# A graph network with routed experts on one core: where the routing bias is added

## The chip, the core and the metric

One NeuronCore of a Trainium2 chip runs the whole program in one launch. The metric is device time in microseconds (us), from the first to the last instruction and what lies around them. Engines are named as in the profile: PE (TensorE, its weight loads PEld), DVE (VectorE), ACT (ScalarE), POOL (GpSimd), SP (SyncE, which only issues DMAs here). Times within the run are counted from the start of the span.

## What is computed

The input is 3125 nodes of 128 features and a sorted list of 103125 edges. The features are normalised (layernorm, then ReLU) and go through a small network of three layers; its output is added to the input. Cut to what matters:

```
h = x @ W_in + b_in
for l in range(3):
    agg = segment_sum(h[src], dst) / deg
    logits = concat([h, agg]) @ router_W[l] + router_b[l]      # 8 experts
    gates, idx = softmax over the top 2 of the logits
    moe = gates-weighted sum of the two chosen experts of agg  # 4 weak, 4 strong
    conf = sigmoid(h @ conf_W[l] + conf_b[l])
    h = h + conf * moe
out = h @ W_out + b_out
```

The kernel makes `conf` a ninth column of the routing weights and of the bias, so a row of logits has nine numbers.

## The kernel before

The nodes are 25 blocks of 128 rows. Nothing is scheduled by a planner: each engine has its own hand-written stream of instructions, and the streams meet at semaphores. `hold` is a wait on a semaphore and an increment of another one that nobody reads. There are five kinds of stage, one after the other.

- **Opening stage** (to about 104 us). For each block PE transposes the normalised rows (L665), projects them with W_in (L673), transposes the result `h_new` (L142) and multiplies it with the upper half of the routing weights (L149). The loop is written so that one turn does L665 of block b, L673 of block b-1, L142 of block b-2 and the logits of block b-3. DVE adds the input bias (L563) and splits `h_new` in an upper and a lower part (L122, L124). ACT copies the transposed block (L130) and the nine logits of every row (L135) out of PSUM, into `hT` and `h_logits`.
- **Edge stage** (to about 480 us). One-hot matrices of the edges are built on DVE and ACT and multiplied on PE (L696), which gives the adjacency matrix; it goes to DRAM. DVE makes keys of the edges (from L572) as soon as they are in; POOL works on them (L411 to L418), and PE turns them (L703).
- **Stage A** of a layer: 25 blocks of `adjacency @ h` on PE (L1678), the mean of the neighbours on DVE (L1454, L1456), its transpose (L1650) and its product with the lower half of the routing weights on PE (L1658). DVE adds this to `h_logits` (L1463), picks the two experts, and POOL scatters the rows.
- **Stage B**: the experts, in units of 256 rows.
- **Stage C**, after layers 0 and 1: for each block DVE adds the parts of h (L962) and the experts' results that SP and POOL have fetched (L943, L952) into `h_new` (L967). ACT makes the upper part (L1413), DVE the lower one (L1619). PE transposes the block (L142) and makes the logits of the block before it for the next layer (L149, L152). ACT copies `hT` (L130) and then the logits of the block before (L135). The DVE loop has four blocks a turn, those of PE and ACT two. `join` lets all engines meet at the end. A last stage like it projects to the output and has no logits.

The part that matters is `logits_of_block`. Two products of 128 rows accumulate the logits in PSUM, and a third one of a single row, `ones_row` (1x128 ones) with `route_b_sb` (1x9), adds the bias; its end sets the semaphore `hl_done`, on which ACT's copy L135 waits. It is called for 25 blocks in the opening stage and for 25 in each of the two stages C, 75 times in all.

Of the kernel before, what the change touches and what calls it, by code (L numbers as in the profile page):

```python
# [25 lines left out]
F32 = mybir.dt.float32  # L26
# [6 lines left out]
ALU = mybir.AluOpType  # L33
AX = mybir.AxisListType

P = 128
# [3 lines left out]
def gnn_program(nc, x, edges, dst, w_in, b_in, route_w, route_b, pieces, weak_b, b1, b2, w_out, b_out, out):  # L40
    N, IN = x.shape
    E = edges.shape[0]
    LAYERS, _, KR, NE1 = route_w.shape
    NE = NE1 - 1
    NWEAK = weak_b.shape[1]
    NSTRONG = NE - NWEAK
    WQ = pieces.shape[1]
    KH = KR // 2
# [3 lines left out]
    NB = (N + P - 1) // P  # L52
# [26 lines left out]
    with ExitStack() as ctx:  # L79
        def sb(name, shape, dt, c=ctx):  # L80
            return c.enter_context(nc.sbuf_tensor(name, list(shape), dt))

        def sem(name):
            return ctx.enter_context(nc.semaphore(name))
# [4 lines left out]
        h_logits = sb("h_logits", [P, NB, NE1], F32)  # L89
        rdeg = sb("rdeg", [P, NB], F32)  # L90
        route_sb = sb("route_sb", [P, LAYERS, KR, NE1], F32)
        route_b_sb = sb("route_b_sb", [1, LAYERS, NE1], F32)
        identf = sb("identf", [P, P], F32)
        onesb = sb("onesb", [P, P], BF16)
        before_b = sb("before_b", [P, P], BF16)
        ones_row = sb("ones_row", [1, P], F32)
        expert_no = sb("expert_no", [P, NE], F32)
        region_0 = sb("region_0", [P, NE], F32)
        slow_flag = sb("slow_flag", [1, 1], I32)
# [1 line left out]
        hT = sb("hT", [P, 2, KH, P], F32)  # L101
        bank = [ctx.enter_context(nc.psum_tensor(f"bank{i}", [P, 512], F32)) for i in range(8)]
# [3 lines left out]
        def hold(eng, s, value):  # L106
            eng.wait_ge(s, value)
            eng.sem_inc(held, 1)  # L108
# [7 lines left out]
        hl_done = sem("hl_done")  # L116
        hl_kept = sem("hl_kept")
# [27 lines left out]
        def logits_of_block(pe, n, u, layer):  # L145
            pe.wait_ge(hT_ready, n + 3)
            hold(pe, hl_kept, n + 1)
            for k in range(KH):
                nc.tensor.matmul(bank[4 + u][:, 0:NE1], hT[:, u, k, :],  # L149
                                 route_sb[:, bass.ds(layer, 1), k, :].rearrange("p o e -> p (o e)"),  # L150
                                 start=(k == 0), stop=False)
            nc.tensor.matmul(bank[4 + u][:, 0:NE1], ones_row[:],  # L152
                             route_b_sb[:, bass.ds(layer, 1)].rearrange("p o e -> p (o e)"), start=False, stop=True
                             ).then_inc(hl_done, 1)

# [1 line left out]
        with ExitStack() as c1:  # L159
# [61 lines left out]
            s_wait = sem("s_wait")  # L221
# [42 lines left out]
            def _(sp):  # L264
# [6 lines left out]
                sp.dma_start(w_in_sb[:], w_in).then_inc(s_wait, 16)  # L271
                sp.dma_start(b_in_sb[:], b_in.rearrange("(o f) -> o f", o=1).to_broadcast([P, H])).then_inc(s_wait, 16)
                sp.dma_start(route_sb[:], route_w.rearrange("l p k e -> p l k e")).then_inc(s_wait, 16)
                sp.dma_start(route_b_sb[:], route_b.rearrange("(o l) e -> o l e", o=1)).then_inc(s_wait, 16)


                sp.wait_ge(start_ready, 1)
# [56 lines left out]
            def _(pool):  # L334
# [3 lines left out]
                nc.gpsimd.memset(identf[:], 0.0)  # L338
                nc.gpsimd.memset(onesb[:], 1.0)
                nc.gpsimd.memset(before_b[:], 1.0)  # L340
                nc.gpsimd.memset(ones_row[:], 1.0)
                nc.gpsimd.memset(ones1[:], 1.0)
                nc.gpsimd.memset(epsc[:], EPS)
                nc.gpsimd.memset(piece[:], 0.0)
# [304 lines left out]
            def _(pe):  # L649
# [27 lines left out]
                for b in range(NB + 3):  # L677
                    if b < NB:
                        transpose_x(b)
                    if 1 <= b < NB + 1:  # L680
                        project(b - 1)
                    if 2 <= b < NB + 2:
                        transpose_block(pe, b - 2, b % 2)
                    if b >= 3:
                        logits_of_block(pe, b - 3, (b - 3) % 2, 0)
# [291 lines left out]
        with ExitStack() as c2:  # L977
# [103 lines left out]
            def before_layer(eng):  # L1081

                _, (units, strong, loads, stores) = nc.values_load_multi_w_load_instructions(
                    plan[0:1, NE:NE + 4], engines=[eng.engine], min_val=0, max_val=LAYERS * UNITS)
                return units, strong, loads, stores

            def counts_of(eng, l):

                hold(eng, plan_ready, l + 1)
                _, counts = nc.values_load_multi_w_load_instructions(  # L1090
                    plan[0:1, 0:NE], engines=[eng.engine], min_val=1, max_val=REGION // TOK)
                return counts
# [334 lines left out]
            def _(dve):  # L1427
# [9 lines left out]
                def phase_a(l):  # L1437
                    nc.vector.tensor_copy(next_slot[:], region_0[:])
                    nc.vector.tensor_copy(plan[:, NE:NE + 4], before_f[:])
                    dve.drain()  # L1440

                    def weights(u, q):
# [171 lines left out]
                def phase_c(l):  # L1614
# [18 lines left out]
                    lower(NB - 1, 0)  # L1633

                layers(phase_a, phase_b, phase_c, dve)

            @block.tensor
            def _(pe):
# [120 lines left out]
                def phase_c(l):  # L1759
                    def step(b, u):  # L1760
                        n = NB * (l + 1) + b
                        transpose_block(pe, n, u)
                        logits_of_block(pe, n - 1, 1 - u, l + 1)

                    transpose_block(pe, NB * (l + 1), 0)
                    with pe.Fori(0, TRIPS) as i:
                        for k in range(2):
                            step(2 * i + 1 + k, 1 - k)
                    logits_of_block(pe, NB * (l + 2) - 1, 0, l + 1)
# [141 lines left out]
```

## Time and profile before

| | |
|---|---|
| median of 3 runs | 1755.94 us (1751.59 to 1756.0) |
| the profiled execution | 1755.95 us, span 1754.3 us |
| PE, matmuls | 1358.4 us busy, 77% of the span |
| DVE | 1003.4 us, 57% |
| ACT | 871.5 us, 50% |
| POOL | 517.6 us, 30% |
| mean granted TensorE clock | 0.868 |

The profiled execution has the time of the median. No engine is busy throughout, and the stages follow each other with little overlap, so each stage is read by itself. "Idle before" an instruction is told with its releaser, the one that ended the wait; "issue" means that the engine waited for nothing that the profile shows.

### The profile page before, as it was taken

The page shows a single profiled execution, that of the slowest core. Times are in us where ns is not written, and L with a number is a line of the kernel's source. Part 1 is how long each engine was busy: PE and PEld are TensorE (multiplying, and loading weights), DVE is VectorE, ACT ScalarE, POOL GpSimd, SP SyncE. Part 2 cuts the span into 40 slices and gives each one's busy share as a digit, 9 for nine tenths or more (in the row PEclk, how much of TensorE's full clock was granted, in tenths as well). Part 3 has the DMA queues.
Part 4 walks back from the last instruction along what each step waited for, and adds up shares of the span by engine and source line. Part 5 has one row for each costly group of instructions (what it writes and reads, how often), then busy time and mean ns, then how long its engine had stood idle before and what let it go on. Part 6 is the DMA issues. An engine that isn't in the chain of part 4 may idle for free. (4 is left out here: it accounts for less than half of the span.)

```text
span 1754.3 us, 43309 instructions
## 1 busy us (share of the span) xinstructions
PE 1358.4 (77%) x7959; PEld 1058.7 (60%) x7959; DVE 1003.4 (57%) x4120; ACT 871.5 (50%) x1963; POOL 517.6 (30%) x675
## 2 busy tenths in 40 slices
PE   3986877868669994699479998369589999369926
PEld 2853333333357773599467776359577777359924
DVE  6466777767626664566344666456453666456634
ACT  1255665646546761366236665236445766136601
POOL 6231212110022322533331233253331323253322
PEclk9998898989879997899659999798857999799955
DMA  2005554535646651422545563343454655242255
GB/s 63 5 4 141 141 141 130 146 100 149 191 163 200 205 183 58 121 88 80 129 87 179 193 209 127 82 137 90 121 115 138 209 195 171 68 142 81 83 122 113
DMA packets 140458, 223.70 MB, mean 128 GB/s; under 512 B 32585, under 2 KB 107361, under 8 KB 140362
## 3 DMA queue, kind: packets, MB, share of 16 engines
q1 hardware_dynamic: 108378, 167.00, 32.5%
q0 software_dynamic: 31984, 55.64, 11.6%
q8 instruction: 33, 0.54, 0.1%
q14 instruction: 63, 0.52, 0.1%
HBM read 130.47 MB, written 94.08 MB: 128 GB/s over the span
## 5 line engine op out<-in xcount | busy, mean ns | idle before, releaser
L1678 PE MATMUL bank<-h_parts,shared 128*128 128x512 f32 x1875 | 485.7, 407 | 28.2 <-ACT shared L1306 28.2
L1678 PEld LDWEIGHTS bank<-h_parts,shared 128*128 128x128 f32 x1875 | 341.6, 191 | 92.1 <-issue 28.4
L696 PE MATMUL bank<-oh_m,oh_s 128*128 128x400 f16 x980 | 214.5, 353 | 79.3 <-DVE oh_m L595 67.2
L595 DVE TENSOR_SCALAR oh_m<-iota_m,key_m 128x400 f16<-128x400 f16 x980 | 245.3, 321 | 50.8 <-PE bank L696 43.8
L1281 POOL DMA_INDIRECT token_results<-stage,dest x180 | 180.0, 1000 | 306.4 <-DVE stage L1582 141.8
L1262 POOL DMA_INDIRECT slot_inputs<-phase_buffer,slot_now x150 | 150.5, 1003 | 383.6 <-DVEq L1506 270.9
L1306 ACT ACTIVATE shared<-at_in_sb 128x640 fp32r<-128x640 f16 x375 | 242.6, 725 | 3.5 <-issue 1.6
L696 PEld LDWEIGHTS bank<-oh_m,oh_s 128*128 128x128 f16 x980 | 86.9, 100 | 190.5 <-issue 151.4
L477 ACT ACTIVATE piece<-bank 128x400 f16<-128x400 f32 x196 | 99.0, 505 | 138.7 <-PE bank L696 136.4
L1705 PE MATMUL bank<-identf,hT 128*128 128x128 f32 x360 | 69.4, 296 | 123.4 <-ACT hT L1376 73.3
L490 ACT ACTIVATE oh_s<-bank 128x512 f16<-128x512 f32 x250 | 143.4, 597 | 2.5 <-PE bank L710 2.2
L142 PE MATMUL bank<-identf,h_new 128*128 128x128 f32 x200 | 66.4, 436 | 95.1 <-DVE h_new L967 84.4
L1567 DVE TENSOR_TENSOR stage<-bank,bias 128x256 f32 x174 | 71.1, 421 | 100.0 <-PE bank L1719 52.4
L1705 PEld LDWEIGHTS bank<-identf,hT 128*128 128x128 f32 x360 | 43.0, 149 | 133.5 <-issue 133.5
L1369 ACT ACTIVATE shared<-bank 128x256 fp32r<-128x256 f32 x180 | 64.6, 386 | 101.4 <-PE bank L1705 79.1
L1729 PE MATMUL bank<-shared,w_hi 128*128 128x256 f32 x608 | 110.7, 284 | 5.2 <-DVE shared L1562 5.2
L1320 ACT ACTIVATE phase_buffer<-bank 128x256 f32<-128x256 f32 x75 | 28.9, 385 | 169.3 <-PE bank L1650 169.3
L1747 PE MATMUL bank<-w_hi,shared 128*128 128x256 f32 x608 | 112.4, 285 | 0.0
L1393 ACT ACTIVATE phase_buffer<-bank,b_sb 128x256 f32<-128x256 f32 x152 | 72.6, 478 | 67.0 <-PE bank L1729 66.5
L1719 PE MATMUL bank<-w_hi,shared 128*128 128x256 f32 x392 | 105.2, 331 | 0.0
L1376 ACT ACTIVATE hT<-phase_buffer 128x512 f32 (+1 forms) x93 | 58.7, 632 | 87.7 <-DMA phase_buffer<-slot_inputs 56.2
L142 PEld LDWEIGHTS bank<-identf,h_new 128*128 128x128 f32 x200 | 35.6, 214 | 108.9 <-DVE h_new L967 89.3
(198 smaller groups left out, 2527.4 us busy)
## 6 DMA issues: line engine op xcount, KB each, us to landing
at_in_sb<-at_scratch SPq DMA_DIRECT2D x75, 800.0 KB, 4.7
slot_inputs<-fill SPq DMA_DIRECT2D x24, 1161.0 KB, 9.1
phase_buffer<-slot_inputs SPq DMA_DIRECT2D x96, 258.0 KB, 2.8
at_scratch<-piece SPq DMA_DIRECT2D x25, 800.0 KB, 3.5
stage<-in_pieces SPq DMA_DIRECT2D x60, 256.0 KB
phase_buffer<-token_results SPq DMA_DIRECT2D x48, 128.0 KB, 2.5
phase_buffer<-token_results POOLq DMA_DIRECT2D x48, 128.0 KB, 3.2
y_got<-token_results SPq DMA_DIRECT2D x24, 128.0 KB, 2.5
```

The costliest lines, as they stand in the source:

```text
L142: last = nc.tensor.transpose(bank[6 + u][:, k * P:(k + 1) * P], h_new[:, u, k * P:(k + 1) * P], identf[:])
L490: nc.scalar.activation(oh_s[:, half, GRP * g:GRP * (g + 1)].rearrange("p c n -> p (c n)"), bank[6 + g % 2][:], ACT.Relu).then_inc(hot_s_re ...
L595: last = nc.vector.tensor_scalar(oh_m[:, gi % 2, c], iota_m[:], key_m[:, par, s:s + 1], None, ALU.is_equal)
L696: last = nc.tensor.matmul(bank[gi % 4][:, 0:MW], oh_s[:, half, gi * CH + c], oh_m[:, gi % 2, c], start=(c == 0), stop=(c == CH - 1))
L1262: nc.gpsimd.indirect_dma_start(out=slot_x[:], out_offset=bass.IndirectOffsetOnAxis(ap=slot_now[0:rows, v % 2, k:k + 1], axis=0), in_=agg_o ...
L1281: nc.gpsimd.indirect_dma_start(out=results[:], out_offset=bass.IndirectOffsetOnAxis(ap=dest[:, p, s:s + 1], axis=0), in_=y_sb[:, p, s], in ...
L1306: last = nc.scalar.activation(at_r[:, u].rearrange("p s d -> p (s d)")[:, cols], at[:, cols], ACT.Copy)
L1678: last = nc.tensor.matmul(bank[u][:, 0:2 * H], at_r[:, slot, s, :], h_parts[:, s].rearrange("p k f -> p (k f)"), start=(a + s == 0), stop= ...
L1705: last = nc.tensor.transpose(bank[x_bank[s]][:, k * P:(k + 1) * P], x_now[:, s, k * P:(k + 1) * P], identf[:])
L1719: last = nc.tensor.matmul(bank[3 + s][:, 0:H], a[:, k, s], w[:, e, k * H:(k + 1) * H], start=(j == 0), stop=(j == 5))
L1729: last = nc.tensor.matmul(bank[unit_bank[f]][:, 0:TOK], w[:, NWEAK + KH * (e - NWEAK) + k, f * P:(f + 1) * P], a[:, k].rearrange("p s n -> ...
L1747: last = nc.tensor.matmul(bank[3 + s][:, 0:H], a[:, f, s * P:(s + 1) * P], w[:, q, cols], start=(f + j == 0), stop=(f == KF - 1 and j == 2))
```

## The change

The one-row product of each block goes. Its two sister products keep their places, and the second of them now ends the group in PSUM and sets `hl_done`. The bias is loaded to all 128 partitions, and at the head of stage A of each layer DVE adds it to the logits of all 25 blocks at once, 225 numbers a partition. The tile of ones and its memset go.

```diff
-        route_b_sb = sb("route_b_sb", [1, LAYERS, NE1], F32)
+        route_b_sb = sb("route_b_sb", [P, LAYERS, NE1], F32)
...
-        ones_row = sb("ones_row", [1, P], F32)
...
             for k in range(KH):
-                nc.tensor.matmul(bank[4 + u][:, 0:NE1], hT[:, u, k, :],
-                                 route_sb[:, bass.ds(layer, 1), k, :].rearrange("p o e -> p (o e)"),
-                                 start=(k == 0), stop=False)
-            nc.tensor.matmul(bank[4 + u][:, 0:NE1], ones_row[:],
-                             route_b_sb[:, bass.ds(layer, 1)].rearrange("p o e -> p (o e)"), start=False, stop=True
-                             ).then_inc(hl_done, 1)
+                last = nc.tensor.matmul(bank[4 + u][:, 0:NE1], hT[:, u, k, :],
+                                        route_sb[:, bass.ds(layer, 1), k, :].rearrange("p o e -> p (o e)"),
+                                        start=(k == 0), stop=(k == KH - 1))
+            last.then_inc(hl_done, 1)
...
-                sp.dma_start(route_b_sb[:], route_b.rearrange("(o l) e -> o l e", o=1)).then_inc(s_wait, 16)
+                sp.dma_start(route_b_sb[:], route_b.rearrange("(o l) e -> o l e", o=1).to_broadcast([P, LAYERS, NE1])
+                             ).then_inc(s_wait, 16)
...
-                nc.gpsimd.memset(ones_row[:], 1.0)
...
                 def phase_a(l):
                     nc.vector.tensor_copy(next_slot[:], region_0[:])
                     nc.vector.tensor_copy(plan[:, NE:NE + 4], before_f[:])
+                    hold(dve, hl_kept, NB * (l + 1) + 2)
+                    nc.vector.tensor_tensor(h_logits[:], h_logits[:],
+                                            route_b_sb[:, bass.ds(l, 1)].to_broadcast([P, NB, NE1]), ALU.add)
                     dve.drain()
```

On PE, one turn of the opening stage (from its middle) reads before:

```order
L142 MATMUL bank<-identf,h_new 128x128 x2
L149 MATMUL bank<-route_sb,hT 128x9 x2
L152 MATMUL bank<-route_b_sb,ones_row 128x9
L665 MATMUL bank<-identf,x_all 128x128
L673 MATMUL bank<-w_in_sb,h 128x256
```

The row of L152 is gone after the change, here and in stage C; the rest stands as it did.

On DVE, the head of stage A, up to the first use of the logits, after the change (its lines have other numbers there: L1435 is L1438 of before, L1436 is L1439, and L1454 to L1463 are the same):

```order
L1435 COPY next_slot<-region 128x8
L1436 CAST plan<-before_f 1x4
L106 ISA
L1438 ISA
L1438 TENSOR_TENSOR h_logits<-h_logits,route_b_sb 128x225
L106 ISA
L106 REGISTER_ALU
L1454 TENSOR_SCALAR phase_buffer<-bank,rdeg 128x256
L1456 SCALAR_TENSOR_TENSOR phase_buffer<-bank,rdeg,phase_buffer 128x256
L1463 TENSOR_TENSOR lg<-bank,h_logits 128x9
```

The addition and the wait ahead of it stand before the mean of block 0 (L1454), which they delay if DVE has no time to spare there.

## Rows read from the trace of the kernel before

**Rows 1.** Busy time by window: window, its length, PE, PEld, DVE, ACT, POOL, PEclk, DMA, GB/s

```profile
50.00:90.00 40.00, 40.00 (x155) 35.28 (x155) 16.10 (x42) 11.71 (x42) 7.83 (x15) 1.00 0.07 5
857.00:912.00 55.00, 44.04 (x187) 40.20 (x188) 30.17 (x73) 22.51 (x72) 18.21 (x22) 0.50 0.55 103
```

**Rows 2.** Single lines, weight loads: count, duration ns min/median/max, first and last start

```profile
L152 PEld LDWEIGHTS bank<-route_b_sb,ones_row x150: 283/306/328, 34.5 to 1326.9; 1*128 1x128 f32 x150
...
L142 PEld LDWEIGHTS bank<-identf,h_new x200: 179/224/230, 31.7 to 1748.7; 128*128 128x128 f32 x100
...
L1650 PEld LDWEIGHTS bank<-identf,phase_buffer x150: 137/140/224, 507.2 to 1497.3; 128*128 128x128 f32 x150
```

**Rows 3.** Timeline of PE's weight loads, opening stage: start, duration, engine, line

```profile
51.80 0.50 PEld L152 LDWEIGHTS bank<-route_b_sb,ones_row 1*128 1x128 f32 x2
52.32 0.18 PEld L665 LDWEIGHTS bank<-identf,x_all 128*128 128x128 f32 x1
...
98.08 0.50 PEld L673 LDWEIGHTS bank<-w_in_sb,h 128*128 128x128 f32 x2
```

**Rows 4.** Timeline, 37 to 48 us, of POOL, DVE and PE

```profile
37.89 8.74 POOL L402 TENSOR_TENSOR near<-own,coef 128x5120 f16<-128x5120 f32 x1
...
39.80 6.98 DVE L122 CAST h_parts<-h_new 128x256 fp32r<-128x256 f32 x1
...
47.67 0.69 PE L142 MATMUL bank<-identf,h_new 128*128 128x128 f32 x2 [2.70 <-DVE h_new L563]
```

**Rows 5.** Groups by line, 48 to 100 us: count, busy us, mean ns, idle before

```profile
L152 PE MATMUL bank<-route_b_sb,ones_row 1*128 1x9 f32 x36 | 10.7, 368 | 0.0
```

**Rows 6.** Timeline, 101 to 106 us, end of the opening stage

```profile
101.88 0.69 POOL L411 CAST key_k<-src_k 128x40 f32<-128x40 int32 x4 [35.30 <-DVEq L584]
...
103.58 0.59 PE L152 MATMUL bank<-route_b_sb,ones_row 1*128 1x9 f32 x2
105.72 0.66 PE L703 MATMUL bank<-identf,key_k 128*120 128x128 f32 x2 [1.55 <-POOLq L419]
```

**Rows 7.** Timeline, two blocks of the first stage C, DVE and ACT

```profile
860.31 0.42 DVE L962 TENSOR_TENSOR h_new<-h_parts 128x256 f32 x1 [0.53 <-issue]
860.65 0.42 DVE L1619 TENSOR_TENSOR h_parts<-h_new,h_parts 128x256 f32 x1
...
861.92 0.18 ACT L135 ACTIVATE h_logits<-bank 128x9 f32 x1 [0.87 <-PE bank L152]
...
862.20 0.42 DVE L962 TENSOR_TENSOR h_new<-h_parts 128x256 f32 x1 [0.52 <-issue]
862.80 0.43 DVE L1619 TENSOR_TENSOR h_parts<-h_new,h_parts 128x256 f32 x1 [0.17 <-ACT h_parts L1413]
```

**Rows 8.** Waits in the first stage C: total us, times, longest

```profile
PE bank L142 <- DVE h_new L967: 28.5, 19, 17.8
...
DVE h_new L967 <- DMA phase_buffer<-token_results: 13.3, 3, 11.2
...
DVE h_parts L1619 <- ACT h_parts L1413: 1.6, 7, 0.5
```

**Rows 9.** Timeline, end of the first stage C, PE

```profile
913.11 0.59 PE L152 MATMUL bank<-route_b_sb,ones_row 1*128 x2
...
914.58 0.59 PE L152 MATMUL bank<-route_b_sb,ones_row 1*128 x2
```

**Rows 10.** Timeline, heads of stage A of layer 0 and layer 1

```profile
507.26 0.66 PE L1650 MATMUL bank<-identf,phase_buffer 128*128 128x128 f32 x2 [5.25 <-DVE phase_buffer L1456]
...
931.36 0.48 DVE L1454 TENSOR_SCALAR phase_buffer<-bank,rdeg 128x256 f32<-128x256 f32 x1 [10.69 <-PE bank L1678]
```

**Rows 11.** Timeline of the start: issue of the bias, first transposes on PE

```profile
8.82 0.34 SPq L274 DMA_DIRECT2D route_b_sb<-in_route_b  x1
...
20.91 0.69 PE L665 MATMUL bank<-identf,x_all 128*128 128x128 f32 x2 [1.58 <-issue]
```

**Rows 12.** Waits of DVE in the edge stage

```profile
DVE src_hi L572 <- DMA ed<-in_edges: 42.4, 10, 4.9
```

## The prediction

> **What bounds the kernel now.** The one-row products run in three places only, the opening stage and the two stages C, so I read those stages and the points where the next stage starts, not the shares of the whole span.
>
> First the busy time by window [rows 1]. From 50 to 90 us PE has work for 40.00 of 40.00 us while DVE has 16.10 and ACT 11.71: PE paces the opening stage, and the two engines it feeds have room. In stage C PE is busy 44.04 of 55 us and no engine is full, so a chain over several engines paces it. Next, the level of PE's clock, because it sets what a product costs. The clock column gives 1.00 for the opening stage and 0.50 for stage C [rows 1], but a load for L142, which runs in those two kinds of stage and the last one alone, has a median of 224 ns and never more than 230, while the same load in stage A (L1650), where the clock is high, takes 140 [rows 2]. The opening stage therefore runs at the 1.2 GHz level whatever the column says. The one-row product has two weight loads of 306 ns each, partly overlapped [rows 2]; one row is not cheap.
>
> The timeline gives what it takes from PE: loads of L152 begin at 51.80, those of the next product at 52.32, **0.52 us** with no gap on PE [rows 3].
>
> **The sum, part by part.**
>
> *Opening stage.* A POOL operation of 8.74 us holds a DVE cast for 6.98 us, and PE then waits 2.70 us, until 47.67 [rows 4]. The four products before that point save nothing: PE would only wait some 2 us longer for the same DVE instruction. From 48 to 100 us there are 36 matmul records of L152, two a block, so 18 blocks, with no idle time before them [rows 5], and PE's row without a wait is unbroken up to the last projection, L673 at 98.08 [rows 3]. That one releases DVE's last block, then the keys, then POOL at 101.88, then PE at 105.72 [rows 6]. The last three products come after L673; PE ends them at 103.58 + 0.59 = 104.17 and waits 1.55 us for POOL, so they are worth nothing. The term is 18 x 0.52 = **-9.4 us**. Its bounds: with all 21 products after 47.67 on the path, 10.9; if ACT or DVE became the pace at half of the gain, 4.7. I take 9.4, because both are under half busy. What follows, the edge stage, starts from DVE's keys and I carry the shift through it unchanged.
>
> *Stage C, the body.* PE waits here for DVE's L967 before 19 of 25 blocks [rows 8], so PE's own 0.52 us is mostly slack. But ACT copies the logits in order: L135 waits for the one-row product until 861.92, its L1413 comes after it, and DVE's L1619 waits for L1413 [rows 7]. Where it does not wait, L1619 starts 860.65 - 860.31 = 0.34 us after L962; where it does, 862.80 - 862.20 = 0.60 [rows 7]. That is 0.26 us, and it occurs in two of the four blocks of a turn, though the profile names ACT in 7 of them only [rows 8]. ACT's copy comes 0.5 us earlier after the change, more than the 0.26 to be recovered, so the wait goes entirely and DVE's own sequence is the pace. The last blocks are paced by DMA: L967 waits for it three times [rows 8], 11.2 us before the first block and 2.1 us in all before the last two, and the transfers of those two go back to block 19. Up to there 9 blocks have the long form: with 0.24 us each (the later ones of a pair read a little less than 0.26), **-2.2 us** a stage. Bounds: nothing, if the fetch of results holds the stage; 19 x 0.52 = 9.9 us, if PE held every block. I take 2.2, since 19 waits of PE speak against the upper bound, and since DMA is named at the head and the end alone.
>
> *Stage C, the end.* After the last L967 the rest is on PE: two one-row products, at 913.11 and 914.58, with the last logits between them [rows 9]; then ACT's copy and the meeting of all engines. The second saves 0.52, the first a little less, since the last transposed block is ready only about when the first one's place comes free: **-1.0 us** a stage. Bounds 0.5 and 1.04.
>
> *The added operation.* An addition of 128x256 takes 0.42 us [rows 7]; 225 numbers are 0.37 of it in proportion. With the wait ahead of it I take 0.5. Bounds: 0.2, if most of it fits into the pause in which DVE drains anyway, and 0.8, if the wait costs as much again. In layer 1, and in layer 2 likewise, DVE waits 10.69 us for PE's first block [rows 10], which covers it; if that cover were gone it would cost the same 0.5 a layer. In layer 0 there is none: PE waits 5.25 us for DVE's mean of block 0 [rows 10]. So **+0.5 us**, once. By the Trainium skill's "SBUF — State Buffer" (Who interferes with whom), an addition with both inputs in SBUF can have to wait for a GpSimd operation that reads there, as the cast does above (6.98 us); POOL only issues DMAs then, so the sum would be the same or larger by one such issue.
>
> *The rest.* The bias now arrives as 128 short rows instead of one. It is asked for at 8.82 and PE, which waits for it ahead of the blocks, starts on them at 20.91 [rows 11], after DVE has normalised them; 12 us are enough for 14 KB, so it costs nothing, and if it were late, everything would move by its lateness. The memset on POOL saves nothing for the same reason.
>
> The sum is -9.4 - 2 x (2.2 + 1.0) + 0.5 = -15.3 us. Against the profiled execution, 1755.95 us, this gives **1740.7 us**; the median of the runs shown, 1755.94, is the same number.
>
> One rule would change the first term. The Trainium skill, "TensorE: Matmul & The Clock Gate" (What's actually happening), has the clock rise to 2.4 GHz once PE has been busy for a while. By that rule the opening stage, with PE busy throughout, should run at the upper level, and a smaller cost of the one-row product would be left to save. The trace does not agree up to 100 us: the loads read 224 ns, not 140.
>
> **The rivals.**
>
> *A. Stage C is held by something else* (chance 0.14). If the ring of four result buffers (SP's fetch, POOL's adding fetch) is as slow as DVE, L967 just waits for DMA instead of L1619 for ACT. For it: DMA already sets the last two blocks. Against: only three DMA waits in 25 blocks. Time: 1755.95 - 9.4 - 2.0 + 0.5 = 1745.1.
>
> *B. The clock in the opening stage changes level* (0.04). If PE's load in that stage without the small products lets the clock rise, or it is high in other executions, the product is worth only 140/224 of 0.52, 0.32 us, and the first term is 5.8: about 1744.2. (If the rest of the stage sped up as well, it would be less than that.)
>
> *C. PE paces stage C after all* (0.03). Then 2 x 9.9 instead of 2 x 2.2: 1725.3. Against it stand the 19 waits.
>
> *D. The shift is swallowed* (0.06). The edge stage could be held by its transfers rather than by its start. Then 9.4 vanishes, and together with A only 1.5 us is left: 1754.5, no change. Against: the transfers of this stage are asked for by its own progress.
>
> *E. The edge stage gets slower* (0.03). DVE waits 10 times, 42.4 us in all, for edges to land behind large stores and clears [rows 12]. If the earlier start put each fetch further behind a store, by 2.5 us each, 25 us would come on top: 1765.7, slower. It decides from (15.3 + 5.3) / 10 = 2.1 us a wait. Against: fetches and stores are issued by the same queue in the same order, only earlier.
>
> That the change does not do what it says is hardly possible: the rows of L152 are gone from PE's order.
>
> **How the numbers follow.** The forecast has 0.70. A measurement of this kernel tells about 0.3%, 5.3 us, from no change. Faster by more than that are the forecast, A, B and C, 0.91, which I take as 0.90; within it D and a remainder, 0.07; slower E, 0.03. The range must hold the forecast with its bounds (1.5 us more in the opening stage, some 2 us more in each stage C) and A and B on the other side, and the runs themselves spread over 4.4 us: 1733 to 1748.
>
> **What would show it.** In the changed profile, 0.52 us less lies between one block and the next in the opening stage (PE still without idle), PE's wait before 47.67 is some 2 us longer, POOL's L411 first starts near 92.5 instead of 101.88 and PE's L703 near 96.3 instead of 105.72. In stage C L1619 never waits for ACT up to block 20, a turn of four blocks is 0.5 us shorter, and PE still waits for L967. The new addition takes about 0.4 us three times, and only in layer 0 is the mean behind it later. The forecast is wrong if L967 begins to wait for DMA in the body of stage C, if the opening stage shows new waits of PE for ACT or DVE, or if the edge stage is longer than before by more than 2 us.

## The result, and the profile after

The changed kernel takes **1728.25 us** (median of 4 runs, 1722.23 to 1731.36) against 1754.0 us of the kernel before (4 runs, 1751.59 to 1756.0, the three of the table ahead and one more): ratio 0.985, 95% interval [0.9814, 0.9885]. Run again beside other kernels it gave 1728.29 us and a ratio of 0.9856 [0.9826, 0.9885]. The forecast was 1740.7 us with a range from 1733 to 1748. The sign was right; the gain is 25.75 us, not 15.3, and the time is below the range.

The profiled execution took 1725.43 us (span 1723.8), 30.5 us less than the profiled one of before. Where that went, in us, by the starts of the same instructions in both traces (a stage A counts from DVE's L1438, now L1435, to its L1557, which follows the last block; a stage C from its first L967, now L964, to the start of the next stage A):

| stretch | before | after | difference |
|---|---|---|---|
| start to the first keys (first L572, now L569) | 100.57 | 74.60 | -25.97 |
| edge stage, and from there to stage A | 404.78 | 403.51 | -1.27 |
| stages A, three | 536.51 | 538.54 | +2.03 |
| stages B, three | 526.49 | 526.71 | +0.22 |
| stages C, two | 123.17 | 117.64 | -5.53 |
| last stage | 62.79 | 62.83 | +0.04 |

So 26.0 of 30.5 us come from the opening stage, where 9.4 were forecast.

**The opening stage.** Busy time by window of the trace after: window, its length, busy time of PE, PEld, DVE, ACT and POOL with their counts, granted clock of PE, DMA share, GB/s.

```profile
38.00:42.00 4.00, 2.34 (x18) 1.84 (x16) 3.91 (x2) 1.39 (x6) 4.00 (x1) 1.00 0.01 0
42.00:45.00 3.00, 0.00 (x0) 0.00 (x0) 3.00 (x1) 0.00 (x0) 3.00 (x1) 0.97 0.03 2
...
48.00:52.00 4.00, 4.00 (x18) 3.55 (x17) 2.61 (x7) 1.68 (x6) 1.87 (x4) 0.50 0.10 6
...
52.00:56.00 4.00, 4.00 (x21) 3.49 (x20) 2.29 (x6) 1.39 (x6) 2.07 (x4) 0.62 0.15 13
56.00:60.00 4.00, 4.00 (x35) 3.70 (x34) 3.44 (x10) 2.29 (x11) 1.64 (x3) 1.00 0.12 9
```

From 48 to 52 us there are 18 matmul records in 4 us at a granted clock of 0.50; from 56 to 60 there are 35 at 1.00. PE is busy all the time in both, so busy time alone says nothing; the count does. This time the clock column means what it says from 38 us on: the clock rose to 2.4 GHz at 38.0 us, fell at 44.8, during a wait of PE, and rose again at 55.1. The loads show the moment (timeline of PE's weight loads, after: start, duration):

```profile
51.70 0.23 PEld L141 LDWEIGHTS bank<-identf,h_new 128*128 128x128 f32 x1
...
52.34 0.98 PEld L148 LDWEIGHTS bank<-route_sb,hT 128*128 128x128 f32 x4
53.05 0.37 PEld L662 LDWEIGHTS bank<-identf,x_all 128*128 128x128 f32 x1
...
53.94 0.23 PEld L141 LDWEIGHTS bank<-identf,h_new 128*128 128x128 f32 x1
...
55.65 0.36 PEld L141 LDWEIGHTS bank<-identf,h_new 128*128 128x128 f32 x2
55.98 0.53 PEld L148 LDWEIGHTS bank<-route_sb,hT 128*128 128x128 f32 x4
...
56.81 0.36 PEld L141 LDWEIGHTS bank<-identf,h_new 128*128 128x128 f32 x2
```

Read two things here. A turn at the low level is 53.94 - 51.70 = 2.24 us. Before it was 2.86, from one load of a one-row product to the next (same view, before; the one between, at 51.80, is in [rows 3]):

```profile
48.94 0.50 PEld L152 LDWEIGHTS bank<-route_b_sb,ones_row 1*128 1x128 f32 x2
...
50.80 0.98 PEld L149 LDWEIGHTS bank<-route_sb,hT 128*128 128x128 f32 x4
...
54.66 0.50 PEld L152 LDWEIGHTS bank<-route_b_sb,ones_row 1*128 1x128 f32 x2
```

So the product cost **0.62 us, not 0.52**. Without it the next block's load (L662) starts 0.71 us after L148's first, where before L152 followed 1.00 after L149's first and the next load 0.52 later: 0.81 us less. Of this 0.19 us comes back, as the load of L141 now follows L662's 0.89 us later, and before L142's (at 53.02) followed L665's after 0.70. And a turn at the high level is 56.81 - 55.65 = **1.16 us**. From 55.87 to 72.64 us there are 14 turns, 1.20 us each on average: the later ones take 1.22, since loads of L141 then wait for DVE's `h_new` (1.5 us in all from 60 to 70 us, line shown with the experiments), and DVE is busy for 8.45 of those 10 us. At the high level DVE begins to set the pace.

The head of the stage, and its end (timelines of PE, POOL and DVE, after):

```profile
37.80 8.74 POOL L399 TENSOR_TENSOR near<-own,coef 128x5120 f16<-128x5120 f32 x1
...
38.47 8.22 DVE L121 CAST h_parts<-h_new 128x256 fp32r<-128x256 f32 x1
...
47.58 0.69 PE L141 MATMUL bank<-identf,h_new 128*128 128x128 f32 x2 [7.24 <-DVE h_new L560]
...
75.92 0.70 POOL L408 CAST key_k<-src_k 128x40 f32<-128x40 int32 x4 [9.39 <-DVEq L581]
...
79.76 0.66 PE L700 MATMUL bank<-identf,key_k 128*120 128x128 f32 x2 [4.21 <-POOLq L416]
```

PE resumes at 47.58, as before at 47.67 [rows 4]: what it saves ahead of that point is waited for, as forecast. The wait grew by more than forecast, as the clock was high from 38.0 us. POOL's first L408 is at 75.92 (101.88 before [rows 6]), PE's L700 at 79.76 (105.72).

**Stage C.** Waits from 830 to 885 us: engine, line, waited for, us in total, times, longest.

```profile
PE bank L141 <- DVE h_new L964: 37.3, 25, 17.5
...
DVE h_new L964 <- DMA phase_buffer<-token_results: 14.8, 7, 11.2
...
DVE h_parts L1619 <- ACT h_parts L1410: 0.8, 1, 0.8
```

L1619 waited for ACT 7 times [rows 8]; the one time left is the last block. L964 waits for DMA 7 times instead of 3; two of the four new waits are in the last four blocks, and the two in the body cost under 0.1 us each against a block of before. The first 21 of L964, before and after (single lines: count, duration, first and last start):

```profile
L967 DVE TENSOR_TENSOR h_new<-h_new,phase_buffer x21: 424/425/426, 856.7 to 901.7; 128x256 f32<-128x256 f32 x21
```

```profile
L964 DVE TENSOR_TENSOR h_new<-h_new,phase_buffer x21: 424/426/427, 830.0 to 872.5; 128x256 f32<-128x256 f32 x21
```

45.0 us became 42.5 (45.04 and 42.59 from the unrounded starts): 0.5 us for each four blocks.

The end of stage C, before and then after (timelines):

```profile
908.68 0.88 POOL L952 DMA_DIRECT2D phase_buffer<-token_results  x1 [3.69 <-DMA phase_buffer<-token_results]
...
911.36 0.42 DVE L967 TENSOR_TENSOR h_new<-h_new,phase_buffer 53x256 f32<-53x256 f32 x1 [1.08 <-DMA phase_buffer<-token_results]
...
915.30 0.18 ACT L135 ACTIVATE h_logits<-bank 128x9 f32<-128x9 f32 x1 [1.22 <-PE bank L152]
917.85 0.59 POOL L1250 DMA_DIRECT2D bias<-in_weak_b  x1 [8.29 <-issue]
```

```profile
879.39 0.88 POOL L949 DMA_DIRECT2D phase_buffer<-token_results  x1 [4.02 <-DMA phase_buffer<-token_results]
...
882.14 0.42 DVE L964 TENSOR_TENSOR h_new<-h_new,phase_buffer 53x256 f32<-53x256 f32 x1 [1.12 <-DMA phase_buffer<-token_results]
...
885.27 0.18 ACT L134 ACTIVATE h_logits<-bank 128x9 f32<-128x9 f32 x1 [0.94 <-PE bank L148]
888.56 0.59 POOL L1247 DMA_DIRECT2D bias<-in_weak_b  x1 [8.29 <-issue]
```

ACT's last copy comes 3.94 us after the last L967 before and 3.13 after the last L964 now, 0.81 sooner. But POOL's next instruction starts 9.17 us after its last adding fetch in both. Most of that is the `drain` with which POOL enters `join` (L924, now L921): its record is 7.89 to 7.92 us long in both stages C of both traces.

**The addition**, head of stage A of layer 0 (timeline, after):

```profile
478.11 0.17 DVE L1435 COPY next_slot<-region 128x8 f32<-128x8 f32 x1 [30.14 <-POOLq L1244]
...
478.49 0.40 DVE L1438 TENSOR_TENSOR h_logits<-h_logits,route_b_sb 128x225 f32<-128x225 f32 x1
479.36 0.48 DVE L1454 TENSOR_SCALAR phase_buffer<-bank,rdeg 128x256 f32<-128x256 f32 x1 [0.48 <-issue]
...
480.57 0.66 PE L1650 MATMUL bank<-identf,phase_buffer 128*128 128x128 f32 x2 [4.80 <-DVE phase_buffer L1456]
```

It takes 0.40 us (0.37 was the estimate) and the first mean starts 1.25 us after the head of the stage instead of 0.70.

### The profile page after: what moved, and what is told of

Its sections match the earlier page's. It is cut to its first block and busy times, and to the rows that moved or that the text cites. A ratio compares the mean times of both kernels' runs of the same rounds, so it can differ in the third digit from the quotient of the medians.

```text
span 1723.8 us, 42990 instructions
## 1 busy us (share of the span) xinstructions
PE 1301.5 (76%) x7809; PEld 1003.8 (58%) x7809; DVE 1004.4 (58%) x4123; ACT 871.3 (51%) x1963; POOL 517.6 (30%) x674
## 5 line engine op out<-in xcount | busy, mean ns | idle before, releaser
L141 PE MATMUL bank<-identf,h_new 128*128 128x128 f32 x200 | 62.6, 413 | 118.1 <-DVE h_new L964 102.8
L141 PEld LDWEIGHTS bank<-identf,h_new 128*128 128x128 f32 x200 | 31.8, 200 | 130.1 <-DVE h_new L964 108.5
```

## The experiments

Each of the twelve kernels ran beside the kernel before, on the same chip, and its ratio is to that: 1754.68 us (25 runs) for e1 to e4, 1755.35 (21) for e5 to e8, 1754.38 (23) for e9 to e12. "Keys" is the start of the first L572 in the profiled execution.

### Which part of the change gives the time

**e1_open_removed**: the kernel before without the product in the opening stage; layer 0's bias is added by DVE ahead of its wait for the zeroed results.

```
-  logits_of_block(pe, b - 3, (b - 3) % 2, 0)            # opening stage
+  logits_of_block(pe, b - 3, (b - 3) % 2, 0, False)     # no one-row product
+  hold(dve, hl_kept, NB + 2)
+  nc.vector.tensor_tensor(h_logits[:], h_logits[:], route_b_sb[:, 0:1].to_broadcast([P, NB, NE1]), ALU.add)
   dve.wait_ge(zeroed, 1)
```

> One-row products removed in the opening stage only (DVE adds layer 0's bias before stage A, in idle time); stage C as before. Theory (the missing products let TensorE's clock rise in the opening stage): the granted clock rises before 60 us, PE's key transposes first start near 80 instead of 105.7, and the time is 25 to 27 us under before, 1728. Rival 1 (the high clock of the changed kernel's trace was chance, or came from something else): only 18 x 0.52 = 9.4 us come back, 1744.6, and the first key transposes are near 96.

Measured 1732.12 us, ratio 0.9876 [0.9844, 0.9908], keys at 75.70. **e2_stage_c_removed** is the other half: the product stays in the opening stage and is gone from the stages C; DVE adds a separate table `route_add` (zeros for layer 0) as in the change.

> One-row products kept in the opening stage, removed in the two stages C; the addition on DVE stands in all three stages A (it adds zeros in layer 0). Theory: the clock stays at its lower level up to about 115 us, the first key transposes stay near 105.7, each stage C is 3.2 us shorter, layer 0's stage A starts 0.5 us later: 5.9 us under before, 1748.1. Rival 1: a third of such runs or more shows the high clock in the opening stage too, and is 20 us faster.

Measured 1754.24 us, ratio 0.9996 [0.9985, 1.0007], keys at 99.89. So the opening stage alone brings nearly all of the gain. In e2 the stages C were 2.5 and 2.0 us shorter, but the stages A 6.4 us longer together: that was expected by neither theory, and e8 to e10 follow it.

### What lifts the clock in the opening stage

e5_changed_again is the changed kernel as it is.

> The changed kernel once more, as it is, beside the next three. The clock rises in the opening stage again (first key transposes before 82 us); 1722 to 1732 us, a spread of some 9 us, wider than the 7 us of before, because the moment of the rise differs from run to run.

Measured 1728.29 us, keys at 74.20. Four kernels change what PE does between two blocks.

**e3_full_rows**: before, with the bias product of 128 rows (a row of 1/128 each), in all stages.

```
-  ones_row = sb("ones_row", [1, P], F32)        # memset 1.0
+  ones_row = sb("ones_row", [P, P], F32)        # memset 1.0 / P
```

> As before, with the bias product of 128 rows (stationary 128x128 of 1/128, moving 128x9 with the bias in every row) in place of the one-row product: as many instructions, the same columns, only more rows of the array at work. Theory in its narrow form (the rows at work count for the clock): the clock rises in the opening stage, blocks take some 1.6 us there instead of 2.86, the first key transposes start near 85, and the time is 20 us under before, 1734. Rival 2 (what counts is that PE has less to do): the clock stays low, all as before, 1754.

**e4_open_half**: as e1, but the product stays in every second block of the opening stage.

> The one-row product kept for every second block of the opening stage and for all of stage C; DVE adds the bias to the other blocks of layer 0 before stage A. At the lower clock 9 products fewer on the path: 4.7 us, 1749. If half of them are few enough for the clock to rise, the first key transposes start before 90 and the time is 21 to 24 us under before, 1731. The theory leaves both open; which of them it is says how near to the edge the opening stage ran.

**e6_open_spaced**: the changed kernel, with PE waiting for ACT's copy of the logits after each block of the opening stage.

```
   last.then_inc(hl_done, 1)
+  if spaced: pe.wait_ge(hl_kept, n + 3)
```

> The changed kernel, but in the opening stage PE waits after each block's logits until ACT has copied them: the same products, with a pause of some 0.7 us a block, so that a block takes as long as it did with the one-row product (2.9 us). Theory 1 (the clock follows how densely the longer products come; the one-row product only took time from them): the clock stays low in the opening stage, first key transposes near 106, 1748. Theory 2 (the one-row products as such keep the clock down): it rises, blocks take about 1.9 us, 1737 or less.

**e7_open_more_work**: before, with one more product of 128x256 a block in the opening stage, whose result nothing reads.

```
   hold(pe, hl_kept, n + 1)
+  nc.tensor.matmul(bank[4 + u][:, H:2 * H], hT[:, u, 0, :], w_in_sb[:], start=True, stop=True)
```

> The kernel before with its one-row products, and one more product in each block of the opening stage (128 rows, 256 columns, its result is used by nobody). Theory 1: the long products now fill more of PE's time, the clock rises, a block takes about 2.0 us at the higher level instead of 2.86, and the kernel gets faster by adding work: about 1738. Theory 2: the one-row products are still there, the clock stays low, a block takes 0.9 us more, 1771.

| kernel | median us (runs) | ratio, interval | turn, us | keys |
|---|---|---|---|---|
| e3_full_rows | 1750.62 (10) | 0.9979 [0.9967, 0.9991] | 2.67 | 96.98 |
| e4_open_half | 1748.51 (10) | 0.9945 [0.9916, 0.9974] | 2.24 and 2.86 in turn | 94.61 |
| e6_open_spaced | 1749.85 (8) | 0.9971 [0.996, 0.9983] | 2.77 | 98.23 |
| e7_open_more_work | 1771.99 (4) | 1.01 [1.0085, 1.0116] | 3.71 | 115.65 |

The turns are read from PE's timelines; in e6 it shows the pause, 0.35 us for ACT, in each:

```profile
59.78 0.48 PE L664 MATMUL bank<-identf,x_all 128*128 128x128 f32 x1 [0.36 <-ACT h_logits L134]
...
62.55 0.48 PE L664 MATMUL bank<-identf,x_all 128*128 128x128 f32 x1 [0.35 <-ACT h_logits L134]
```

The windows from 60 to 70 us with the load of the transposes under each: first the changed kernel (L141), then e3 (L142), e6 (L141) and e7 (L142).

```profile
60.00:70.00 10.00, 10.00 (x76) 8.27 (x75) 8.45 (x25) 5.88 (x27) 3.30 (x6) 1.00 0.13 9
L141 PEld LDWEIGHTS bank<-identf,h_new 128*128 128x128 f32 x16 | 1.8, 141 | 1.7 <-DVE h_new L560 1.5
```

```profile
60.00:70.00 10.00, 10.00 (x42) 8.85 (x42) 4.14 (x11) 3.26 (x12) 3.27 (x6) 1.00 0.12 7
L142 PEld LDWEIGHTS bank<-identf,h_new 128*128 128x128 f32 x8 | 1.8, 230 | 1.1 <-issue 0.8
```

```profile
60.00:70.00 10.00, 8.94 (x35) 7.50 (x34) 3.89 (x11) 2.82 (x11) 2.87 (x6) 1.00 0.11 6
L141 PEld LDWEIGHTS bank<-identf,h_new 128*128 128x128 f32 x8 | 1.8, 230 | 1.1 <-issue 0.8
```

```profile
60.00:70.00 10.00, 10.00 (x38) 8.63 (x37) 2.46 (x8) 2.21 (x9) 3.19 (x6) 0.50 0.12 7
L142 PEld LDWEIGHTS bank<-identf,h_new 128*128 128x128 f32 x6 | 1.4, 230 | 0.9 <-issue 0.6
```

The mean load is 141 ns in the changed kernel and 230 in the other three, whether the clock column says 1.00 or 0.50: the column keeps 1.00 until the first change of the clock that the trace records, so a load's duration is the safer witness.

One more window of e7, ahead of the long POOL operation's end, where the kernel before has 15 matmul records in the same 4 us:

```profile
38.00:42.00 4.00, 4.00 (x28) 3.51 (x26) 3.60 (x2) 1.66 (x7) 4.00 (x1) 1.00 0.01 0
```

What follows. A bias product of full rows leaves the level low as well, so it is not that the product has only one row. A short pause of PE after each block keeps it low too (e6), although all one-row products are gone. Of e4's ten runs eight take 1746.7 to 1752.4 us and two 1730.04 and 1736.12; by their times these two look like the changed kernel, but the one profiled execution was a low one, so this is an inference. e7 has both answers in one trace: with more work the clock was high from about 35 us, which it was not in the kernel before, and after PE's wait for the cast it was low up to the end of the stage, with PE busy for 10.00 of 10.00 us. So neither "more work lifts it" nor "work without gaps lifts it" covers the seven kernels, and **what measure the chip takes stays open**. What is shown is the outcome from PE's wait on: with the product gone and no pause put in, the stage reached 2.4 GHz in all five traces (the changed kernel twice, e1, and e11 and e12 below, in e12 only at 71.8 us, near the end of the stage); with the product in all blocks or half of them, or with the pause, in none.

### What the addition costs, and where stage C's gain went

**e8_addition_only**: before, with DVE adding a table of zeros at the head of each stage A.

```
+  route_add = sb("route_add", [P, LAYERS, NE1], F32)
   identf = sb("identf", [P, P], F32)
```

> The kernel before with the addition on DVE at the head of each stage A, of a table of zeros, and nothing removed. My sum had +0.5 us, layer 0 alone: 1755.2. The run with the products removed in stage C alone came out 6 us over its sum, with every stage A 1.3 to 2.7 us longer; if the addition is what makes them so, this one is 4 to 6 us slower than before, 1760.

Measured 1759.06 us, ratio 1.0021 [1.0012, 1.003]: 3.7 us slower, with stages A longer by 2.3, 1.9 and 3.2 us. That is far more than an instruction of 0.40 us. But each block of stage A took some 0.05 us more (6.68 us instead of 6.63 on average in layer 1), from the first to the last, which an addition at the head can't do. e2 and e8 share a new tile of 108 bytes a partition, after which every later tile lies 108 bytes further. So both were run again with a tile of 512 bytes:

```
-  route_add = sb("route_add", [P, LAYERS, NE1], F32)
+  add_room = sb("add_room", [P, 128], F32)
+  route_add = add_room[:, 0:LAYERS * NE1].rearrange("p (l e) -> p l e", l=LAYERS)
```

> As e8_addition_only (the kernel before, with DVE adding a table of zeros to the logits at the head of each stage A), but the table of zeros lies in a tile of 512 bytes a partition instead of 108, so that the tensors declared after it keep their alignment. Theory 1, the 3.7 us of e8 were mostly the shifted addresses: the blocks of stage A take 6.63 us again as in the kernel before, not 6.68, stages A are longer by 0.5 to 1 us each, and the time is 1 to 2 us above the kernel before. Theory 2, the addition itself costs that much (its place ahead of the first mean changes how the stage runs): 3 to 4 us again, blocks of 6.68.

Measured 1755.44 us, ratio 1.0005 [0.9996, 1.0014]. The means of the 25 blocks of stage A of layer 0, in e8 and then in e9 (single lines: first and last start):

```profile
L1461 DVE SCALAR_TENSOR_TENSOR phase_buffer<-bank,rdeg,phase_buffer x25: 482/484/487, 508.2 to 670.5; 128x256 f32<-128x256 f32 x25
```

```profile
L1462 DVE SCALAR_TENSOR_TENSOR phase_buffer<-bank,rdeg,phase_buffer x25: 482/484/485, 508.0 to 669.2; 128x256 f32<-128x256 f32 x25
```

162.3 us became 161.2; before has 161.0. In layer 1 they span 160.4 us in e2 and e8 and 159.1 to 159.5 in the other twelve traces, so the shift of the tiles is what made the blocks longer. By the times, the addition itself costs 1.0 us of the whole, as theory 1 had it; the interval, -0.7 to +2.5, includes zero. The traces tell more. The three stages A together take 537.6 to 538.6 us (mean 538.1) in the six traces with the addition at their head and no tile of 108 bytes (after, e5, e6, e9, e10, e11), and 535.6 to 536.5 (mean 536.0) in the five without it there (before, e1, e3, e4, e7): 2.0 us more. A part of it is in layer 2, where the forecast took the addition as covered. The means of that stage's 25 blocks, before and then after (single lines):

```profile
L1456 DVE SCALAR_TENSOR_TENSOR phase_buffer<-bank,rdeg,phase_buffer x25: 482/484/485, 1338.6 to 1496.6; 128x256 f32<-128x256 f32 x25
```

```profile
L1456 DVE SCALAR_TENSOR_TENSOR phase_buffer<-bank,rdeg,phase_buffer x25: 483/484/485, 1305.6 to 1464.5; 128x256 f32<-128x256 f32 x25
```

158.0 us became 158.9 (158.8 to 158.9 in all six, 158.0 to 158.1 in the five): the fourth interval is 6.94 us instead of 6.57, and from there on every fourth is some 0.1 us longer, up to the 20th. Why is open.

> As e2_stage_c_removed (one-row products kept in the opening stage, gone from the stages C, bias of layers 1 and 2 added by DVE), with the table in a tile of 512 bytes a partition instead of 108. Theory 1, what the stages C saved in e2 (2.5 and 2.0 us in the traces) was given back by the shifted addresses: blocks of stage A of 6.63 us, stages C 2 to 3 us shorter each, and the whole 3 to 5 us below the kernel before. Theory 2, it is given back for the addition's own sake: the same as before again, within 1 us.

Measured 1750.95 us, ratio 0.9981 [0.997, 0.9991]: 3.4 us faster than before (expected 3 to 5) where e2 gained nothing. So what the stages C save does reach the end; in e2 the shifted tiles took it back.

The sizes of stage C come from all traces together: six with the one-row product there (before, e1, e4, e7, e8, e9) and seven without (after, e2, e5, e6, e10, e11, e12). Means in us, with minus without (in the second stage C the 0.41 comes from e10, e11 and e12, whose last four blocks took longest):

| part of stage C | first | second | forecast |
|---|---|---|---|
| first 20 intervals of L967 | 45.05 - 42.69 = 2.36 | 45.10 - 42.91 = 2.19 | 2.2 |
| last four | 8.88 - 9.41 = -0.53 | 8.94 - 9.62 = -0.68 | 0 |
| last L967 to stage A | 8.60 - 8.62 = -0.02 | 5.50 - 5.09 = 0.41 | 1.0 |
| sum | 1.81 | 1.91 | 3.2 |

### A version that beats both

In the profile after, POOL's one product of 8.74 us holds DVE's cast for 8.22 us, PE idles 7.24 us, up to 47.58, and the clock falls at 44.8, during that wait. **e11_near_in_pieces** cuts it:

```
-  nc.gpsimd.tensor_tensor(near[:], own[:]..., coef[:]..., ALU.mult)
+  for c in range(0, BC, 4):
+      nc.gpsimd.tensor_tensor(near[:, c:c + 4], own[:, c:c + 4]..., coef[:]..., ALU.mult)
```

> The changed kernel, with POOL's one multiplication of 128x5120 (8.7 us, which holds a DVE cast and with it PE for 7.24 us, during which the clock fell at 44.8 us) cut into ten of 128x512. Theory 1, this idle time of PE is what lets the clock fall: DVE's cast waits for one piece at most (under 1 us), PE's gap shrinks to under 2 us, the clock that rose at 38 us stays at the high level through most of the opening stage, and the keys come 8 to 14 us earlier than in the changed kernel: about 1716 to 1720 us. Theory 2, the clock level follows something else: only PE's gap goes, the blocks after it stay at 2.24 us for a while, and 3 to 6 us are saved, or nothing if the clock then stays low until 110 us (then about 1740).

Measured 1723.83 us (6 runs, 1712.88 to 1728.09), ratio 0.9821 [0.9794, 0.9848]. PE, DVE and POOL in its timeline:

```profile
39.38 0.44 PE L141 MATMUL bank<-identf,h_new 128*128 128x128 f32 x2 [0.44 <-DVE h_new L562]
...
41.61 0.44 PE L141 MATMUL bank<-identf,h_new 128*128 128x128 f32 x2 [0.85 <-DVE h_new L562]
...
43.83 0.69 PE L141 MATMUL bank<-identf,h_new 128*128 128x128 f32 x2 [0.20 <-DVE h_new L562]
```

```profile
40.12 1.10 DVE L123 TENSOR_TENSOR h_parts<-h_new,h_parts 128x256 fp32r<-128x256 f32 x1
```

```profile
37.56 11.23 POOL L401 TENSOR_TENSOR near<-own,coef 128x512 f16<-128x512 f32 x10
```

PE's one gap of 7.24 us became 0.44 + 0.85 + 0.20 us; DVE's operations beside a piece take up to 1.10 us instead of 0.42; POOL needs 11.23 us instead of 8.74. Keys at 67.85, 6.75 earlier. But the clock still falls (windows of e11):

```profile
38.00:42.00 4.00, 2.71 (x20) 1.91 (x20) 3.74 (x6) 1.39 (x6) 4.00 (x4) 1.00 0.03 0
42.00:45.00 3.00, 2.80 (x14) 2.08 (x13) 2.76 (x5) 1.18 (x4) 3.00 (x4) 0.53 0.00 0
```

From 42 to 45 us PE is busy for 2.80 of 3.00 us at 0.53 granted. So theory 1 holds for the gap and misses for the clock: the gap of 7.24 us is not needed for the fall. (e11 still has short waits ahead of it, 1.29 us in two.)

**e12_add_later** also puts the addition behind the first mean.

> As e11_near_in_pieces, and the addition of the bias stands behind the first mean of each stage A instead of ahead of it, where DVE waits for PE's logits of block 0. Theory 1, the addition cost stage A of layer 0 its 0.55 us because PE waits for that mean: 0.5 us less than e11_near_in_pieces in layer 0 and nothing in layers 1 and 2. Theory 2, the longer stages A come from how blocks of DVE and PE fall together later in the stage: a change of up to 1 us in either direction in any of the three.

Measured 1720.57 us (6 runs, 1716.68 to 1728.7), ratio 0.9806 [0.9792, 0.982], **about 8 us less than the changed kernel**: its interval lies below the [0.9826, 0.9885] of e5. That e12 is better than e11 is not shown, as their intervals overlap. In its trace the first mean of layer 0 is back at +0.70 us, but that stage A is no shorter (175.56 against 175.38), so theory 1 missed; the ones of layers 1 and 2 are 1.2 us shorter each, which speaks for theory 2. In layer 2 the means of the blocks span 158.0 us again, as without the addition: this one trace points to the addition's place ahead of the first mean as what costs there.

e11 and e12 have the same instructions up to the keys, and yet they read 67.85 and 78.06: in e12's profiled execution the clock was low from 44.5 to 71.8 us, in e11's from 42.2 to 49.0. So the moment of the rise is not set by the instructions alone, and by what is open too. e12's trace is the slower, its median the lower. Runs of kernels that reach the high level spread over more: 1722.1 to 1741.8 us in ten of the changed kernel, 1751.1 to 1758.4 in 25 of before.

## Why the prediction was wrong

- **"The opening stage runs at the 1.2 GHz level"**, and with it the first term, 18 x 0.52 = 9.4 us (measured: 26.0), is the step that failed. As a reading of the trace of before it was right (turns of 2.86 us, loads of 224 ns). Carried into the changed kernel it was not: e1, without the products there, reached the high level and took 22.6 us less, e2, with them, stayed low and took no less. So the level depends on what the edit changes; by what measure is open. The parts: 18 products of 0.62 us are 11.2 us, and 14 turns at 1.20 instead of 2.24 us are 14.6; together 25.8 of the measured 26.0 us. With the high level came waits of PE's loads for DVE, one of the signs that the forecast named for being wrong.
- **Rival B** named this ("the clock in the opening stage changes level"), but priced it by the product alone, 1744.2, a smaller gain. Its remark that the rest of the stage could speed up as well was the real case, and was not worked out: 18 turns of 2.34 us at 140/224 of their length save 15.8 us more, which gives 1740.7 - 15.8 = 1724.9, below the range. Its chance, 0.04, was too low as well.
- PE was busy without a gap from 60 to 70 us in after (loads of 141 ns), and just as much in e3 and e7 (230 ns). The Trainium skill, "TensorE: Matmul & The Clock Gate" (What's actually happening), has the clock rise once PE has been busy for a while: the trace of after agrees, those of e3 and e7 do not. The forecast set the rule aside since the kernel before stayed low; its outcome belonged among the rivals with a price.
- **The price of the product**, 0.52 us, was too small by 0.10. It was read as the time until the next load; what counts is the turn with and without it.
- **Where the savings count**: right. PE resumed at 47.58 whatever it had saved before, with a wait 4.5 us longer rather than 2, since part of the work ahead of it ran at the high level; POOL's L408 and PE's L700 followed the keys; the shift went through the edge stage, which kept its length (from the keys to the start of DVE's last instruction 373.59 and 373.22 us). Rivals D and E fell.
- **Stage C, the body**: right in mechanism and size (2.36 and 2.19 us against 2.2). L1619 no longer waits for ACT up to the end, and PE is not the pace (rival C falls).
- **Stage C, the end**: wrong. PE and ACT finish 0.81 us sooner, but POOL's next instruction is 9.17 us after its last adding fetch in the first stage C and 8.76 in the second, in each of the 14 traces, with the product and without, and DVE's stage A starts 8.17 us after that fetch in the second, in each of the 14 as well. POOL's drain, 7.9 us, was not in the sum. And the last four blocks, paced by DMA, give back 0.5 to 0.7 us: rival A's mechanism, for four blocks only. The term was 6.4 us, the traces give 3.7 (1.81 + 1.91).
- **The addition**: 0.40 us and +0.55 us for the first mean of layer 0, as forecast. On the whole the term was too small: 1.0 us by the times (-0.7 to +2.5), 2.0 by the stages A of the traces, against 0.5. "Which covers it" failed for layer 2, whose blocks take 0.8 us more together. The addition waited for no other engine, so the contention that the forecast named did not show.

With the clock left as it was, the same sum with these sizes would give 11.2 + 3.7 - 2.0 = 12.9 us, less than the forecast of 15.3, and in the range. In part that is luck: the product's price was too small, the end of stage C too large. What put the time below the range is the clock, 14.6 us.

## What to carry to other kernels

Where a stretch paced by PE runs at the low clock, treat the level as an outcome of the edit and not as a constant: price a rival in which all work of that stretch changes level, and keep it in the range. The end of a stage belongs to the engine that arrives last, so look for a distance that stays fixed (here from POOL's last fetch, through its drain) before giving value to work that another engine finishes sooner. A new small tile can move every tile behind it: when an experiment costs more than its instructions explain, and evenly over all blocks, look at the addresses first.

## What the runs showed of the hardware beyond that

- An fp32 product of one row costs more than one of 128 rows: 0.62 us a turn (2.86 - 2.24) against 0.43 (e3: 2.67 - 2.24).
- A shift of later tiles by 108 bytes a partition made each block of stage A 0.05 us longer, about 1.2 us a stage, in both kernels that had it; with 512 bytes it was gone. Which tile's address matters is open.
- A drain of POOL behind its last adding fetch lasts 7.9 us (L924, now L921), whatever the other engines save at the end of the stage.
- With PE busy throughout, the opening stage stayed at 1.2 GHz from 47.67 us to its last projection at 98.08 in the kernel before, and half of the products less gave runs on both sides, 1730 and 1750 us, with nothing between 1736.1 and 1746.7 (e4).
